# A one-layer decoder: eight strips' maxima subtracted inside the exps, constants joined into fewer loads, last experts one by one, and new orders

### What is the reference?

```python
# self attention: 16 heads of 16 channels
lat = gelu(x @ Wkd + bkd); lat = lat[..., :64] + lat[..., 64:]
k, v = split(lat @ Wku + bku)
attn = softmax(where(causal, (x @ Wq + bq) @ k.T / 4, -inf))
x = layernorm(x + (attn @ v) @ Wo + bo)
# cross attention: ctx of 32 x 375 x 256
k, v = split(ctx @ Wkv + bkv)
attn = softmax((x @ Wq + bq) @ k.T / 4 - slope[h] * abs(j - q - 263))
x = layernorm(x + (attn @ v) @ Wo + bo)
# experts: all 8 are computed, two are used
probs = softmax(x @ router_w.T); vals, idx = top_k(probs, 2)
out = sum((x @ expert[idx] + probs[idx]) * vals / (sum(vals) + 1e-6))
x = layernorm(x + out)
```

### Which lines change?

1. Of the four strips of a sequence, strips 2 and 3 no longer pass through GpSimd: ScalarE takes one exp for each head (112 x 112) with the minimum as its bias. Strips 0 and 1 stay as they were (`LOWERED = 2`).
2. The two bias rows, the table of slopes and the steps, three loads before, are one load `rows` of 128 rows of 4 KB, stored ready broadcast. The unit square leaves `columns` and comes with the causal mask.
3. The maxima of cross attention are turned by four plain products with 32 output rows each, in place of one transpose.
4. The last pair of experts of the last sequence is two products of 256 columns in two banks, in place of one of 512.
5. The lists of steps of all five engines and the table of banks are new. The lists run long; shown are the loads' list, and of the others the parts on the last steps.

```diff
-CONSTANTS = ("columns", "queries", "keys", "causal", "kv", "outs", "cross", "bias_rows", "steps", "slopes", "near", "alibi")
+LOWERED = 2
+CONSTANTS = ("columns", "queries", "keys", "causal", "kv", "outs", "cross", "rows", "near", "alibi")
...
-COLUMNS = {"eye": P, "bkd": 1, ...
+COLUMNS = {"bkd": 1, ...
...
+        square_sb = sb("square_sb", [P, P + T])
+        eye_f, causal_sb = square_sb[:, 0:P], square_sb[0:T, P:P + T]
...
-        steps_sb = sb("steps_sb", [P, PAST])
-        lows = sb("lows", [T, HALF, P])
+        rows_sb = sb("rows_sb", [P, 2 * C + HALF * P + PAST])
+        bo_row, xbo_row = rows_sb[0:T, 0:C], rows_sb[0:T, C:2 * C]
+        lows = rows_sb[0:T, 2 * C:2 * C + HALF * P].rearrange("p (m r) -> p m r", r=P)
+        steps_sb = rows_sb[:, 2 * C + HALF * P:]
...
-                (load_columns,), (load_queries,), (load_steps,), (load_keys,), (load_xT, 1), (load_causal,),
-                (load_x, 0), (load_bias_rows,), (load_kv,), (load_ctx, 0), (load_ctx, 1), (load_slopes,), (load_outs,),
-                (load_x, 1), (load_cross,), (spread_keys, 0), (load_x, 2), (load_alibi,), (spread_keys, 1),
-                (load_ctx, 2), (load_near,), (load_x, 3), (load_ctx, 3), (stage_weights, 0), (stage_weights, 1),
-                (spread_keys, 2), (stage_weights, 2), (stage_weights, 3), (spread_keys, 3), (store, 0), (store, 1),
-                (store, 2), (store, 3),
+                (load_columns,), (load_queries,), (load_keys,), (load_xT, 1), (load_causal,), (load_ctx, 0),
+                (load_kv,), (load_outs,), (load_x, 0), (load_rows,), (load_cross,), (load_x, 1), (load_ctx, 1),
+                (load_x, 2), (load_near,), (spread_keys, 0), (load_ctx, 2), (load_ctx, 3), (load_alibi,), (load_x, 3),
+                (spread_keys, 1), (stage_weights, 0), (spread_keys, 2), (stage_weights, 1), (stage_weights, 2),
+                (spread_keys, 3), (stage_weights, 3), (store, 0), (store, 1), (store, 2), (store, 3),
...
-                pe.transpose(dst[:, 0:T], lows[0:T, m, :], eye_f[0:T, 0:T]).then_inc(s["lows_mm"], 1)
+                for row in range(0, P, STRIP):
+                    mm = pe.matmul(dst[row:row + STRIP, 0:T], lows[0:T, m, row:row + STRIP], eye_f[0:T, 0:T],
+                                   start=True, stop=True)
+                mm.then_inc(s["lows_mm"], 1)
...
+                if b == nb - 1 and n == PAIRS - 1:
+                    for e in (2 * n, 2 * n + 1):
+                        dst = take(("moe", b, e - PAIRS + 1), s["moe_acc"], b * EXPERTS + e + 1)
+                        split_products(dst[0:T, 0:C], lambda t, g: x2T[b % 2][t][:, g, :],
+                                       lambda t, g: wexp[t][:, g, e * C:(e + 1) * C]).then_inc(s["moe_mm"], 1)
+                    return
...
-                n = b * STRIPS + r
-                act.wait_ge(s["lowered_s_sb"], n + 1)
-                nc.scalar.activation(probs_s[r][:], probs_s[r][:], ACT.Exp, scale=-1.0)\
-                    .then_inc(s["probs_s_sb"], 1)
+                if r < LOWERED:
+                    act.wait_ge(s["lowered_s_sb"], b * LOWERED + r + 1)
+                    last = nc.scalar.activation(probs_s[r][:], probs_s[r][:], ACT.Exp, scale=-1.0)
+                else:
+                    act.wait_ge(s["nmax_s_sb"], b * STRIPS + r + 1)
+                    for j in range(QUADS):
+                        probs = probs_s[r][:, j * T:(j + 1) * T]
+                        last = nc.scalar.activation(probs, probs, ACT.Exp, scale=-1.0,
+                                                    bias=nmax_s[:, r * QUADS + j:r * QUADS + j + 1])
+                last.then_inc(s["probs_s_sb"], 1)
...
-    ("moe", 3, 0): 7, ("moe", 3, 1): 1, ("moe", 3, 2): 5, ("moe", 3, 3): 1
+    ("moe", 3, 0): 4, ("moe", 3, 1): 2, ("moe", 3, 2): 3, ("moe", 3, 3): 1, ("moe", 3, 4): 0
```

More of the change, by code:

```diff
@@ new lines @@
+    ("lat", 0): 3, ("lat", 1): 7, ("logits", 0): 3, ("logits", 1): 2, ("logits", 2): 6, ("logits", 3): 0,
+    ("lows", 0, 0): 4, ("lows", 0, 1): 0, ("lows", 1, 0): 0, ("lows", 1, 1): 7, ("lows", 2, 0): 0,
+    ("lows", 2, 1): 3, ("lows", 3, 0): 2, ("lows", 3, 1): 3, ("moe", 0, 0): 7, ("moe", 0, 1): 0, ("moe", 0, 2): 5,
+    ("moe", 0, 3): 7, ("moe", 1, 0): 7, ("moe", 1, 1): 4, ("moe", 1, 2): 1, ("moe", 1, 3): 2, ("moe", 2, 0): 1,
+    ("moe", 2, 1): 7, ("moe", 2, 2): 5, ("moe", 2, 3): 1, ("moe", 3, 0): 4, ("moe", 3, 1): 2, ("moe", 3, 2): 3,
@@ L92 @@
+    ("moe", 3, 3): 1, ("moe", 3, 4): 0, ("ot", 0): 4, ("ot", 1): 3, ("ot", 2): 1, ("ot", 3): 5, ("otr_s", 0): 1,
+    ("otr_s", 1): 5, ("otr_s", 2): 3, ("otr_s", 3): 3, ("otr_x", 0): 3, ("otr_x", 1): 5, ("otr_x", 2): 0,
[35 rows of a table added]
+    ("wo_s", 0): 7, ("wo_s", 1): 7, ("wo_s", 2): 2, ("wo_s", 3): 0, ("wo_x", 0): 7, ("wo_x", 1): 7, ("wo_x", 2): 5,
+    ("wo_x", 3): 6, ("x1T", 0): 5, ("x1T", 1): 0, ("x1T", 2): 0, ("x1T", 3): 6, ("x2T", 0): 0, ("x2T", 1): 5,
+    ("x2T", 2): 3, ("x2T", 3): 6,
 }
+LOWERED = 2
@@ L95, with decoder_kernel @@
 TAKEN_SELF = "vvaavaavavaavaav"
-CONSTANTS = ("columns", "queries", "keys", "causal", "kv", "outs", "cross", "bias_rows", "steps", "slopes", "near", "alibi")
-COLUMNS = {"eye": P, "bkd": 1, "bq": 2 * HALF, "bk": HALF, "bv": HALF, "xbq": 2 * HALF, "xbk": HALF, "xbv": HALF,
+CONSTANTS = ("columns", "queries", "keys", "causal", "kv", "outs", "cross", "rows", "near", "alibi")
+COLUMNS = {"bkd": 1, "bq": 2 * HALF, "bk": HALF, "bv": HALF, "xbq": 2 * HALF, "xbk": HALF, "xbv": HALF,
            "router": HALF * EXPERTS, "iota": EXPERTS, "own": 2, "slopes": 4, "marks": 2 * 3, "latent": HALF * LATENT2}
-def decoder_kernel(nc, x, x_turned, ctx_turned, columns, w_queries, w_keys, w_outs, w_cross, w_kv, bias_rows, w_staged, causal, alibi,
-                   steps, slopes, near, out):
+def decoder_kernel(nc, x, x_turned, ctx_turned, columns, w_queries, w_keys, w_outs, w_cross, w_kv, rows, w_staged, causal, alibi,
+                   near, out):
@@ L328, in load_kv, with load_rows @@
                 const("kv", xwkv[:], w_kv)
-            def load_bias_rows():
-                const("bias_rows", bias_rows_sb[:], bias_rows.unsqueeze(0).broadcast_to([T, 2, C]))
             def load_alibi():
                 const("alibi", alibi_sb[:], alibi)
[L336 to L340, removed]
+            def load_rows():
+                const("rows", rows_sb[:], rows)
             def load_near():
@@ L485, in turned_self @@
                 n = b * STRIPS + r
+                if n == 0:
+                    awaited(pe, "causal")
                 pe.wait_ge(s["probs_s_sb"], n + 1)
@@ new lines, in _ @@
+                (turned_self, 2, 3), (values_self, 3), (turned_self, 3, 0), (weighted_self, 2), (scores_cross, 0, 0),
+                (out_self_turned, 2), (turned_self, 3, 1), (scores_cross, 0, 1), (x1_turned, 1), (keys_cross, 2, 0),
+                (turned_self, 3, 2), (scores_cross, 0, 2), (turned_self, 3, 3), (keys_cross, 2, 1),
+                (lows_turned, 0, 0), (scores_cross, 0, 3), (att_self_turned, 2), (weighted_self, 3),
+                (scores_turned, 0, 0), (queries_cross, 1), (scores_turned, 0, 1), (lows_turned, 0, 1),
@@ new lines, in _ @@
+                (out_self_turned, 3), (out_self, 2), (scores_turned, 0, 2), (scores_cross, 1, 0),
+                (weighted_cross, 0, 0), (scores_cross, 1, 1), (weighted_cross, 0, 1), (scores_turned, 0, 3),
+                (weighted_cross, 0, 2), (scores_cross, 1, 2), (x1_turned, 2), (values_cross, 2, 0),
+                (weighted_cross, 0, 3), (lows_turned, 1, 0), (scores_cross, 1, 3), (queries_cross, 2),
+                (att_self_turned, 3), (out_cross_turned, 0), (values_cross, 2, 1), (values_cross, 2, 2), (out_self, 3),
@@ new lines, in _ @@
+                (scores_turned, 1, 0), (scores_cross, 2, 0), (att_cross_turned, 0), (lows_turned, 1, 1),
+                (scores_cross, 2, 1), (keys_cross, 3, 0), (scores_turned, 1, 1), (keys_cross, 3, 1),
+                (scores_turned, 1, 2), (out_cross, 0), (x1_turned, 3), (lows_turned, 2, 0), (weighted_cross, 1, 0),
+                (scores_turned, 1, 3), (weighted_cross, 1, 1), (scores_cross, 2, 2), (weighted_cross, 1, 2),
+                (scores_cross, 2, 3), (x2_turned, 0), (queries_cross, 3), (weighted_cross, 1, 3),
@@ new lines, in _ @@
+                (scores_turned, 2, 0), (out_cross_turned, 1), (router, 0), (scores_turned, 2, 1), (scores_cross, 3, 0),
+                (att_cross_turned, 1), (values_cross, 3, 0), (lows_turned, 2, 1), (weighted_cross, 2, 0),
+                (weighted_cross, 2, 1), (scores_turned, 2, 2), (out_cross, 1), (scores_turned, 2, 3),
+                (values_cross, 3, 1), (scores_cross, 3, 1), (experts_pair, 0, 0), (scores_cross, 3, 2),
+                (weighted_cross, 2, 2), (lows_turned, 3, 0), (weighted_cross, 2, 3), (scores_cross, 3, 3),
@@ new lines, in _ @@
+                (experts_pair, 0, 1), (x2_turned, 1), (values_cross, 3, 2), (scores_turned, 3, 0),
```

(100 more changed lines are left out.)

180 lines of the change are left out of this document (38 added, 142 removed), and 70 rows, old and new, of the table BANKS.

### What does the profiler show before the change?

How to read it: one execution, slowest core, us unless ns; L and a number is a source line. 1 busy time by engine, 2 the same in 40 slices (tenths; PEclk the granted TensorE clock), 3 DMA queues, 4 the chain that set the end, 5 groups by cost and what they waited for, 6 DMA issues and landing times.

```text
span 142.4 us, 4687 instructions; the slowest of 8 cores (140.0 to 142.4 us)
## 1 busy us (share of the span) xinstructions
PE 129.2 (91%) x1688; PEld 100.6 (71%) x1688; DVE 101.6 (71%) x444; ACT 78.8 (55%) x194; POOL 92.7 (65%) x124
## 2 busy tenths in 40 slices
PE   6849999999999799899999999999999999999640
PEld 2538877888977577678778779777777777777320
DVE  1030995782799999657793856498998788999971
ACT  4128789699848345768569567665714664021000
POOL 8600799999999732997886799844199852250401
PEclk9999999999999999999999999999999999999995
DMA  4988980470367627303430004600000001000011
GB/s 142 89 178 140 335 249 21 75 134 22 70 159 167 136 78 151 148 0 59 74 135 0 5 7 98 148 14 5 0 7 0 5 0 32 0 8 24 2 32 32
DMA packets 5667, 10.61 MB, mean 74 GB/s; under 512 B 1095, under 2 KB 3639, under 8 KB 5646
## 3 DMA queue, kind: packets, MB, share of 16 engines
q1 hardware_dynamic: 5502, 10.10, 31.3%
q10 hardware_dynamic: 144, 0.23, 0.5%
HBM read 8.33 MB, written 0.46 MB: 62 GB/s over the span
## 4 chain that ended last, share of the span: by engine, by line
PE 69%; issue 11%; DMA 6%; DVE 6%; POOL 4%; SPq 1%; ACT 1%; POOLq 0%; DVEq 0%
PE bank L423 15%; PE bank L416 12%; PE bank L602 10%; PE bank L619 8%; PE bank L580 7%; DMA wku<-in_w_keys_dram 6%; PE bank L489 4%; PE bank L479 3%; PE bank L500 3%; PE bank L410 2%; PE bank L404 2%; DVE lowered_x L1010 2%; PE bank L460 1%; POOL rstd L1186 1%; PE bank L468 1%
## 5 line engine op out<-in xcount | busy, mean ns | idle before, releaser
L1010 DVE CUSTOM_DVE_ANT_0 lowered_x<-bank,alibi_sb 112x375 f32<-112x375 f32 x64 | 31.4, 544 | 8.9 <-PE bank L580 8.7
L845 ACT ACTIVATE probsT_x<-bank 128x336 f32<-128x336 f32 x64 | 24.2, 457 | 11.1 <-PE bank L602 9.8
L1249 POOL TENSOR_TENSOR probsT_x<-probsT_x,near_sb 119x448 f32<-119x448 f32 x16 | 18.3, 1147 | 9.4 <-ACT probsT_x L845 9.1
L1186 POOL TENSOR_TENSOR rstd<-veps,minus_half 112x1 f32<-112x1 f32 x12 | 6.8, 567 | 22.9 <-DVE veps L983 22.9
L1211 POOL TENSOR_TENSOR probs_s<-probs_s,nmax_s 112x448 f32<-112x448 f32 x16 | 14.6, 934 | 9.5 <-DVE nmax_s L953 9.5
L953 DVE CUSTOM_DVE_ANT_0 probs_s<-bank,causal_sb 112x112 f32<-112x112 f32 x64 | 13.3, 270 | 7.0 <-PE bank L479 6.8
L602 PEld LDWEIGHTS bank<-q_strips,k_strips 32*128 32x128 f32 x384 | 12.4, 186 | 4.3 <-issue 3.6
L602 PE MATMUL bank<-q_strips,k_strips 32*128 32x112 f32 x384 | 15.0, 284 | 0.4
L423 PE MATMUL bank<-wexp_hi,x2T_lo 128*112 128x512 f32 x32 | 13.5, 423 | 1.3 <-DVE acc L1092 1.2
L423 PE MATMUL bank<-wexp_hi,x2T_hi 128*112 128x512 f32 x32 | 12.6, 394 | 0.0
L423 PE MATMUL bank<-wexp_lo,x2T_hi 128*112 128x512 f32 x32 | 12.6, 393 | 0.0
(11 more groups left out here) (141 smaller groups left out, 329.4 us busy)
## 6 DMA issues: line engine op xcount, KB each, us to landing
w_stage<-in_w_staged_dram SPq DMA_DIRECT2D x4, 512.0 KB, 5.2
ctxT<-in_ctx_turned_dram SPq DMA_DIRECT2D x4, 376.0 KB, 11.6
k_strips<-k_x SPq DMA_DIRECT2D x32, 46.9 KB, 2.2
near_sb<-in_near_dram SPq DMA_DIRECT2D x1, 833.0 KB
xwkv<-in_w_kv_dram SPq DMA_DIRECT2D x1, 512.0 KB, 11.1
w_cross_sb<-in_w_cross_dram SPq DMA_DIRECT2D x1, 512.0 KB, 9.5
x_in<-in_x_dram SPq DMA_DIRECT2D x4, 112.0 KB, 9.6
out_dram<-y SPq DMA_DIRECT2D x4, 112.0 KB, 1.9
```

Source lines behind the costliest of these rows:

```text
L845: nc.scalar.activation(probsT_x[quad % 3][:, :, r * T:(r + 1) * T], held["st", b, j, r][:, 0:NC * T].rearrange("p (c t) -> p c t", t=T), A ...
L1010: nc.vector.tensor_tensor_reduce(out=lowered_x[n % 3][:], in0=held["sx", b, j, r][0:T, 0:KEYS], in1=alibi_sb[:, m, :], scale=-1.0, scalar= ...
L1249: nc.gpsimd.tensor_tensor(probs, probs, near_sb[:, STRIPS * j:STRIPS * (j + 1), :] .rearrange("p h t -> p (h t)"), ALU.mult).then_inc(s["n ...
```

### How fast was the old version?

| | us |
|---|---|
| time, median of 3 runs (lowest to highest) | 144.88 (144.26 to 145.93) |
| the profiled execution's own time | 144.68 |
| its span, slowest core (others 140.0 to 142.1) | 142.4 |
| TensorE busy | 129.2 (91%) |
| VectorE busy | 101.6 (71%) |
| GpSimd busy | 92.7 (65%) |
| ScalarE busy | 78.8 (55%) |

### What was predicted before the run?

TensorE was taken as the bound, busy 129.2 of 142.4 us, with gains only in its remaining gaps. Terms -1.3 - 0.5 - 0.5 + 0.6 = -1.7 us gave 143.2 us, range 141.2 to 145.3.

### Faster or slower?

The kernel now needs 0.94% less time.

| | before | after |
|---|---|---|
| time, median of 17 runs | 145.94 us | 144.19 us |
| ratio (95% interval) | | 0.9906 (0.9885 to 0.9928) |
| profiled execution, and its span | 144.68, 142.4 us | 144.11, 142.1 us |
| TensorE, VectorE, ScalarE, GpSimd busy | 129.2, 101.6, 78.8, 92.7 us | 130.8, 101.9, 82.9, 85.5 us |
| span of the mean core | 141.8 us (21 executions) | 141.6 us (16 executions) |

The account below looks back on a forecast made before the run.

Parts of the forecast that it names:

- faster by over 1%: Whole kernel: the outcome given chance 0.52, against 0.35 for within 1% and 0.13 for slower by over 1%.
- The front: Start, TensorE's 2.0 us wait for key weights: less traffic queued ahead of them, counted as 1.3 us gained.
- the forecast 0.4 us: Behind the start: gains of 0.5 us at the end and 0.5 from 45 to 60 us, less 0.6 taken off.
- a next wait, on the second turned input: Start: the second turned input soon becomes TensorE's next wait, so 1.3 us counted of up to 1.7.
- The end: Last pair of experts: own banks remove TensorE's 1.2 us wait, single products start the first sum earlier; 0.5 us gained.
- The stretch from 45 to 60 us: 45 to 60 us: TensorE's 1.2 us of idle time may shrink by 0.5 us through the new order.
- The exps of one head: ScalarE, 112 columns: some 220 ns each, 0.3 us more a strip, 2.4 us in all, where ScalarE has room.
- the late bias table: Bias table lands behind more transfers; with ScalarE's load, 0.6 us taken off the gain.
- Worth nothing, since TensorE is full there: One-head exps shorten a strip's way by about 0.6 us, but add nothing to the sum as TensorE is full.
- The 32-row turning: Maxima turned in 32-column pieces: costs well under 1 us.
- The bias table behind the near table: Strongest way to slower: table lands after cross scores, near 42 us; TensorE stands some 3 us, giving 146.5 us.

### Why was the prediction right, and what was mis-sized in it?

The kernel became faster by 1.75 us in the medians (145.94 to 144.19 us), 0.9% by the ratio; forecast were 1.7 us. The forecast time, 143.2 us, came from a first median of before of 144.88 us, which lay 1.1 us under that of all 17 runs, and the ratio fell just short of the "faster by over 1%" that was held likeliest.

The main cause is the one that the forecast put first: the weights of the keys, a load of 256 KB that TensorE had waited 2.0 us for, come earlier, as less traffic stands ahead of them. With that traffic put back and all else as after, the kernel took 146.7 us and not 144.2. In the two traces the weights landed 5.7 to 8.7 us after their issue before and 5.3 to 6.2 us after, and TensorE started the keys at 9.92 us before and at 7.92 us after, in the mean of the eight cores. But that the sum came out so close is in part luck. The front brought more than was put down for it, and behind the front the change does not gain the forecast 0.4 us: it costs 2.2 us. From the start of the keys to the end every core took 131.3 to 131.7 us before and 133.6 to 133.8 us after. So the mean core gained next to nothing, and the gain in time is that the late cores are gone, which the forecast did not speak of.

- **The front, put at 1.3 us.** With 64 KB in the columns and a load of 128 KB that nobody reads put back ahead of the key weights, the mean core took 143.66 us and not 141.62, the slowest 144.55 and not 142.14: 2.0 and 2.4 us (two executions, in another session than those of the kernel after). Estimated had been up to 1.7 us of traffic, of which 0.4 us was held back for a next wait, on the second turned input. No such wait came. On the slowest core the keys started 2.5 us earlier; 2.0 of these were the wait for their weights, and 0.5 a wait for the query weights that the forecast did not count. In the old lists another wait comes next, for the context, which the new list asks for sixth and the old list tenth: with the front alone, in the old lists, the kernel took as long as before (ratio 1.000, 0.992 to 1.009), TensorE waiting up to 2.0 us for the context and 1.6 us behind ScalarE's filling of the key strips. So the earlier weights gain only together with the new lists.
- **The slowest core, not in the forecast.** The time is that of the slowest of eight cores, and the forecast reasoned on one. In a second trace of the kernel before, the key weights kept TensorE waiting for 0 to 4.3 us, and each of the four cores that waited 2.4 us or more had its clock lowered behind it (0.79 granted from 12 to 20 us on the worst, 1.00 on a core that waited 1.5 us) and ended at 143.3 to 146.1 us, the fastest at 140.6. Over 21 executions the mean core took 141.8 us and the slowest 144.1 before; after, over 16, 141.6 and 142.1. The Trainium skill says in "TensorE: Matmul & The Clock Gate", section "What's actually happening", that TensorE runs at 1.2 GHz by default and that activity releases it to 2.4 GHz; by that rule, the trace agrees: the same four products took 1.52 us behind the wait of 4.35 us and 1.02 us behind that of 1.49 us. What draws the cores together is shown only in part. In the traces of the six kernels with fewer bytes ahead of the key weights (the kernel after among them), these landed within 1.4 us of each other and 6.8 us after their issue at the latest; in the four traces with all the old loads, they landed 2.6 to 5.0 us apart and up to 10.9 us after issue. But with the bytes put back ahead of the new loads they landed 0.9 us apart. So the loads that follow have a part in it, which no run took alone.
- **The end, put at 0.5 us.** TensorE's wait of 1.2 us for the last bank and VectorE's of 0.56 us are gone from the trace, as said, and VectorE went from its merge to the last sum in 1.14 us where it had taken 1.63. No run took this part alone.
- **The stretch from 45 to 60 us, put at 0.5 us.** TensorE's idle time fell from 1.18 to 0.68 us, as forecast; from 60 to 120 us it rose from 1.03 to 1.76 us, which was not.
- **The exps of one head, put at 2.4 us of ScalarE's time and, with the late bias table, at 0.6 us of the kernel's.** The first of these was less than half of what it took. An exp of 112 columns took 409 ns and held ScalarE for 306, against the 220 drawn from a line through larger ones; 32 of them are 9.8 us where eight of 448 columns took 4.6. With them alone the kernel before became slower (ratio 1.014, 1.009 to 1.019) and its mean core lost 2.9 us, of which 2.3 are waits for ScalarE. "Worth nothing, since TensorE is full there" failed in the old lists: a full engine has no slack either, and each late strip stops it. In the new lists TensorE's idle time from 12 to 45 us rose only from 0.40 to 0.75 us, though ScalarE was busy for 24.3 of the 25 us from 20 to 45. There the exps are needed all the same: with GpSimd lowering every strip, the kernel took 4.6% longer than the one before, and TensorE waited 5.6 us for GpSimd. What ScalarE's exps cost inside the kernel after was not isolated.
- **The 32-row turning, put at well under 1 us.** Right: with one transpose instead, the cores took 0.5 us less from the start of the keys to the end (six cores of one trace), and the mean core's span was 0.3 us shorter (one execution).
- **The bias table behind the near table**, the way to the other side, did not bite: it was issued at 31.6 us and landed 5.9 us later, and VectorE's first cross maximum at 42.1 us did not wait for it.

The account of the mean core: 141.8 us before, some 2.0 us off for the front, some 1.9 us on for all the rest of the change, 141.6 after. In the traces the rest is 2.2 us: 1.7 us that TensorE is busy longer and 0.5 us that it waits longer, comparing the slowest core of after (keys at 8.41 us) with the fastest of before (keys at 8.56 us, no wait for their weights). The turning is 0.5 us of it; what makes the other 1.7 us, the exps of one head or the new lists, is open. The account of the slowest core: 144.1 before and 142.1 after, of which the distance to the mean core is 2.3 us before and 0.5 after.

TensorE's busy time rose from 129.2 to 130.8 us in a kernel that became faster. The Trainium skill warns in "Trainium Kernel Development and Optimization", section "Performance Expectations", that matmul busy time is a bad metric of how near a kernel is to its limit; the trace agrees.

### What carries over to other kernels?

Count the bytes ahead of the first load that TensorE waits for, and look at that wait on every core: the time is that of the core whose weights come last, and when the clock falls behind its wait it pays more than the wait (some 1.6 us more here). To tell a front from what stands behind it, read on each core when the first real product starts and how long the rest takes from there: here the rest was the same on all cores within 0.4 us, and it showed a loss of 2.2 us that the spans hid. A lead at the front is kept only if the next loads and the engine lists behind it are moved as well; in lists as tight as these, one step that waits for a load stops all behind it (9.7 us here), so loads and lists must be changed and judged together. For small instructions take the duration from a row of that size or measure it: drawn on from larger ones it came out at 220 ns where 306 were held.

### What did the runs show of the hardware?

- The landing of one load of 256 KB, issued at the same place in each core's list (2.1 us), spread over the eight cores from 5.7 to 10.7 us after the issue: TensorE waited for it from 0 to 4.3 us in one execution.
- A wait of 1.6 us in the middle of the work was enough for the granted clock to fall to 0.79 over a stretch of 8 us on some cores (with the steps' load and the filling of the strips moved, near 19 us) and not on others of the same execution, whose span was up to 3.5 us shorter.
- An exp of 112 x 112 with a bias for each row took 409 ns, 306 in a row of them, beside 601 for one of 112 x 448 without: a quarter of the columns, two thirds of the duration.
- A product of float32 with 32 output rows shows two records of some 260 ns, a transpose of the same data one. The eight records of four products filled 0.33 us of the chain of waits twice and 0.19 once; the transpose filled 0.10 to 0.31.
